# A gated cross-attention and mixture-of-experts block: another order of four layer-norm and key groups on VectorE and GpSimd

### What is the reference?

```python
def xattn(x, y):                       # x: layer-normed rows, y: context
    Q = x @ Wq + bq
    K = y @ Wk + bk
    V = y @ Wv + bv
    K_hat = cos(K @ Wr + br)
    probs = softmax(Q @ K_hat.T, axis=-1)          # per batch
    return probs @ V

def moe(x):                            # 8 experts, top 2, capacity 256, H = 512
    w, idx = top_k(softmax(x @ Wg), 2) # weights divided by their sum
    for e in range(8):
        out += combine[:, e] * (gelu(x @ W1[e] + b1[e]) @ W2[e] + b2[e])
    return out

x = x + tanh(g_xattn) * xattn(layernorm(x), ctx)
x = x + tanh(g_ffn)   * moe(layernorm(x))
```

### What does the change do?

GpSimd takes each group's fraction right after that group's inverse deviation; VectorE normalises and rounds group 0 ahead of the statistics of group 1, rounds group 1 and copies the first queries ahead of normalising group 1, and takes the statistics of groups 2 and 3 later. The calls are the same ones; their order alone differs.

```diff
             inv_std1(0)
+            fraction(0)
             inv_std1(1)
-            fraction(0)
+            fraction(1)
             inv_std1(2)
-            fraction(1)
+            fraction(2)
             inv_std1(3)
-            fraction(2)
             fraction(3)
...
             dve.wait_ge(consts_ready, CONSTS)
             stats_x(0)
-            stats_x(1)
             normalise(0)
             round_turns(0)
+            stats_x(1)
+            round_turns(1)
+            copy_q(0)
+            normalise(1)
             stats_x(2)
-            normalise(1)
-            round_turns(1)
+            round_turns(2)
             stats_x(3)
-            copy_q(0)
-            round_turns(2)
             normalise(2)
             round_turns(3)
             copy_q(1)
```

### What did one profiled run look like?

How to read it: one execution, slowest core, us unless ns; L and a number is a source line. 1 busy time by engine, 2 the same in 40 slices (tenths; PEclk the granted TensorE clock), 3 DMA queues, 4 the chain that set the end, 5 groups by cost and what they waited for, 6 DMA issues and landing times.

```text
span 120.0 us, 1861 instructions
## 1 busy us (share of the span) xinstructions
PE 86.7 (72%) x563; PEld 65.8 (55%) x563; DVE 51.0 (43%) x228; ACT 54.8 (46%) x136; POOL 77.8 (65%) x125
## 2 busy tenths in 40 slices
PE   4599998699999899784997999995919199000000
PEld 1248654478799887633336988893819097000000
DVE  0058999757889979489201313213021212020000
ACT  0376795966999785450002476447250607000000
POOL 7535999932955578751367787777878581818280
PEclk9999999999999999999589999999999999955555
DMA  2999999931111121065112114223233322222222
GB/s 60 259 307 371 344 332 333 334 95 46 49 46 44 46 88 47 3 186 157 34 46 68 48 46 39 51 24 66 27 45 45 45 22 22 22 22 22 22 22 22
DMA packets 16074, 11.73 MB, mean 98 GB/s; under 512 B 1217, under 2 KB 14146, under 8 KB 16066
## 3 DMA queue, kind: packets, MB, share of 16 engines
q1 hardware_dynamic: 12674, 9.00, 24.7%
q0 software_dynamic: 2816, 2.16, 13.2%
q10 hardware_dynamic: 576, 0.46, 1.7%
HBM read 8.28 MB, written 3.34 MB: 97 GB/s over the span
## 4 chain that ended last, share of the span: by engine, by line
POOL 26%; PE 22%; DMA 19%; issue 12%; DVE 11%; ACT 4%; POOLq 2%; SPq 1%; DVEq 0%
POOL out L414 12%; DMA out<-ys,scatter_at 11%; DMA x_in<-in_x 6%; PE bank L743 5%; PE bank L725 5%; PE bank L627 4%; POOL frac L305 4%; POOL xe L393 3%; POOL rstd L293 3%; PE bank L616 3%; PE bank L605 2%; DMA xe<-x_rows,gather_at 2%; ACT probs L482 2%; POOLq L53 2%; DVE x L811 2%
## 5 line engine op out<-in xcount | busy, mean ns | idle before, releaser
L414 POOL DMA_INDIRECT out<-ys,scatter_at x16 | 25.3, 1580 | 12.2 <-DVE ys L975 6.4
L531 ACT ACTIVATE hid<-bank,keys_in 128x256 f32<-128x256 f32 x32 | 13.2, 470 | 30.5 <-PE bank L725 30.4
L393 POOL DMA_INDIRECT xe<-x_rows,gather_at x16 | 15.8, 988 | 8.9 <-DMA x_rows<-rows 4.3
L975 DVE SCALAR_TENSOR_TENSOR ys<-bank,xe,weighed_b 128x128 f32<-128x128 f32 x16 | 4.9, 346 | 26.6 <-DMA out<-ys,scatter_at 21.9
L743 PE MATMUL bank<-w,hid 128*128 128x128 f32 x128 | 16.0, 278 | 0.2 <-ACT hid L531 0.2
L725 PE MATMUL bank<-xeT,w 128*128 128x256 f32 x64 | 15.2, 380 | 0.6 <-DVE xeT L966 0.6
L743 PEld LDWEIGHTS bank<-w,hid 128*128 128x128 f32 x128 | 14.9, 192 | 1.3 <-issue 1.0
L587 PE MATMUL bank<-warm_up,ones 128*128 128x128 f16 (+1 forms) x72 | 14.2, 335 | 1.5 <-POOL warm_up L267 1.5
L725 PEld LDWEIGHTS bank<-xeT,w 128*128 128x128 f32 x64 | 11.5, 190 | 2.1 <-issue 0.8
L587 PEld LDWEIGHTS bank<-warm_up,ones 128*128 128x128 f16 x72 | 6.5, 113 | 5.8 <-issue 2.7
L966 DVE COPY xeT<-bank 128x256 f32<-128x256 f32 x8 | 3.4, 425 | 14.2 <-PE bank L715 14.2
(11 more groups left out here) (116 smaller groups left out, 162.6 us busy)
## 6 DMA issues: line engine op xcount, KB each, us to landing
w<-in_W SPq DMA_DIRECT2D x4, 512.0 KB, 7.7
w<-in_W SPq DMA_DIRECT2D x8, 256.0 KB, 7.0
x_rows<-rows SPq DMA_DIRECT2D x2, 544.0 KB, 3.4
x_in<-in_x SPq DMA_DIRECT2D x4, 256.0 KB, 7.1
out<-x SPq DMA_DIRECT2D x8, 128.0 KB, 1.8
yT<-in_ctxT SPq DMA_DIRECT2D x3, 256.0 KB, 7.3
b_all<-in_b SPq DMA_DIRECT2D x1, 512.0 KB, 8.0
yT<-in_ctxT ACTq DMA_DIRECT2D x1, 256.0 KB, 4.5
```

Of the source, the lines that this page charges most:

```text
L393: pool.indirect_dma_start(out=xe[:, j, :], out_offset=None, in_=x2_rows[:, :], in_offset=bass.IndirectOffsetOnAxis(ap=gather_at[:, j:j + 1 ...
L414: pool.indirect_dma_start(out=out[:, :], out_offset=bass.IndirectOffsetOnAxis(ap=scatter_at[:, j:j + 1], axis=0), in_=ys[:, e % 2, j % ST, ...
L531: last = act.activation(hid[:, e % 2, c, :], up_bank[e % 2][c // 2][:, c % 2 * CAPACITY:(c % 2 + 1) * CAPACITY], ACT.Gelu_apprx_tanh, bias ...
```

### What were the times without the change?

| | |
|---|---|
| time, median of 3 runs | 121.96 us (121.63 to 122.64) |
| span of the profiled execution | 120.0 us |
| TensorE (PE) busy | 86.7 us, 72% |
| VectorE (DVE) busy | 51.0 us, 43% |
| ScalarE (ACT) busy | 54.8 us, 46% |
| GpSimd (POOL) busy | 77.8 us, 65% |

### What did the forecast say?

The bound was the chain of waits through GpSimd: from 14.9 us, VectorE's 0.7, 1.1 and 1.2 give 17.9, and GpSimd's 5.5 ends the fourth fraction 2.8 us later. Nearly all of that at the end: 124.8 us, range 123.5 to 125.8.

### What happened to the run time?

Run time went up by 2.8%.

| | before | changed |
|---|---|---|
| time, median of 4 each | 122.30 us (121.63 to 123.12) | 125.86 us (125.24 to 126.42) |
| ratio, 95% interval | | 1.028 (1.0204 to 1.0356) |
| a second measurement, median of 4 of the changed kernel and of 11 of the kernel before | 121.84 us (121.29 to 123.17) | 125.58 us (125.29 to 125.70), ratio 1.0313 (1.027 to 1.0356) |
| span of the profiled execution | 120.0 us | 123.5 us, in the second 123.6 us |
| DVE busy | 51.0 us | 51.6 us |

The kernel became slower by about 3.6 us, with the same work on both engines.

A forecast was written before the change was run, and what follows sets the result against it.

The forecast's parts named there:

- The change fills the idle stretch with the normalising of group 0: VectorE before the statistics of group 1: its 1.43 us idle stretch, waiting for rows of x, takes group 0's normalising.
- The early group 0 does not bring the query matmul forward: TensorE works without a gap up to the first query matmul's end at 14.90 us, so normalising group 0 earlier gains nothing.
- VectorE runs dry from 12.4 to 14.9 us: VectorE, ahead of the copy of the first queries, stands from about 12.4 us until the query matmul ends at 14.9.
- The fourth fraction ends at 23.4 us, 2.8 later: GpSimd's last fraction ends at 23.4 us instead of 20.63, behind the late statistics of group 2.
- The terms behind the copy: From 14.9 us: copy 0.7, normalising group 1 1.1, statistics of group 2 1.2, then GpSimd's deviations and fractions 5.5 us.
- VectorE and ScalarE keep up with that: Up to the fourth fraction at 23.4 us, neither VectorE nor ScalarE was expected to fall behind GpSimd; no size given.
- Nearly the whole 2.8 at the end: Behind the fourth fraction all is one chain, so nearly all its 2.8 us delay reaches the kernel's end.

### Why was the prediction right, and by how much it was off?

The prediction was 124.8 us (123.5 to 125.8), slower, worked out from 121.96 us for the kernel before. Measured were 125.86 and, a second time, 125.58 us against 122.30 and 121.84 us. As it stands, 125.86 is 0.06 us above the range; but the kernel before was also 0.34 us longer in that comparison, and the ratio of 1.028 makes 125.4 us of 121.96. The direction and the mechanism came out, and the size near the upper end.

**The main cause.** VectorE takes its instructions in the order written. In the new order it copies the first queries ahead of normalising group 1 and ahead of the statistics of group 2, and it stands for the matmul that makes those queries: 1.85 us in one trace, 2.72 us in another. The statistics of group 2 then end at 17.7 us instead of 13.1, GpSimd has nothing to do for 2.35 us, and the last fraction, the last cosine and the first softmax all come about 2.55 us later. The number that shows it: with that one statistics call moved ahead of the wait and nothing else changed, the time fell from 125.58 to 123.05 us in the same comparison (ratios to the kernel before 1.0313 and 1.0104). The Trainium skill, PSUM — Partial Sum Buffer, section "Engine vs sequencer instructions", says that the queues of ScalarE, VectorE and GpSimd are strictly first in, first out; the trace agrees, as statistics of rows that had long landed stood 1.85 us behind a copy that could not start.

**"The change fills the idle stretch with the normalising of group 0": half right.** VectorE finished normalising group 0 0.76 us earlier, but it first stood 1.50 us for the inverse deviation from GpSimd. That wait is not in the prediction.

**"The early group 0 does not bring the query matmul forward": right.** Group 0 was normalised at 10.8 instead of 11.56 us, and the matmul ended at 14.65 instead of 14.90 us; in the second trace of the changed kernel it ended at 15.23 us. TensorE had other matmuls in between without a gap.

**"VectorE runs dry from 12.4 to 14.9 us": right in kind.** It stood from 12.84 to 14.69 us, and in the second trace for 2.72 us up to 15.27.

**"The fourth fraction ends at 23.4 us, 2.8 later": right.** Its two traces have 23.18 and 23.75 us, 2.55 and 3.12 later. The terms behind the copy were 0.7, 1.1 and 1.2 us and then 5.5 us on GpSimd; measured from 14.69 us, the statistics ended at 17.66 us, 2.97 us later, and GpSimd took 5.43 us from 17.75 to 23.18. What varies is the start of it, the end of the query matmul.

**"VectorE and ScalarE keep up with that": only just.** Before the last two cosines ScalarE copies the turned rows of group 2, and it stood 2.46 us for them. It then took both cosines one behind the other, and the last one started at 23.22 us, 0.04 us behind the fourth fraction. So a second road, through the late normalising of groups 1 and 2, was as long as the one that the prediction added up. With group 2's statistics moved ahead of the copy, this second road is what is left: the fourth fraction ended at 21.54 us, and the last cosine still only at 22.52, 1.2 us later than before.

**"Nearly the whole 2.8 at the end": the term that was too small.** The difference of the medians is 3.6 and 3.7 us, 0.8 and 0.9 more than forecast. In the first trace of the changed kernel the part from the first exponential to the end of the span takes 98.34 us (123.5 less 25.16) where it took 97.39 before (120.0 less 22.61). Most of these 0.95 us are in one place. The first up-projection of the experts ran in a stretch with a lower granted clock; its eight matmuls took 3.57 us:

```profile
66.84 3.57 PE L725 MATMUL bank<-xeT,w 128*128 128x256 f32 x8 [0.61 <-DVE xeT L966]
```

```profile
66.00:68.00 2.00, 1.39 (x5) 0.76 0.30 70
68.00:70.00 2.00, 2.00 (x6) 0.50 0.26 63
```

The second fence is the table by stretches: the stretch, us of it, TensorE busy (count), granted clock, DMA share, GB/s. From 68 to 70 us the granted clock was 0.50, which is 1.2 GHz of 2.4. TensorE had stood for 1.65 us just before, waiting for the first gather; in the second trace it stood for 1.67 us and the clock stayed at 1.00 from 64 to 72 us, so the standstill alone doesn't account for the fall. In the kernel before, the same eight matmuls took 1.97 us, and its lowest granted clock of this part (0.50 from 58 to 60 us) fell on fill-in matmuls, before the first gathered rows were there. So the first scatter had to wait for its rows:

```profile
71.90 0.95 POOL L393 DMA_INDIRECT xe<-x_rows,gather_at  x1 [0.30 <-issue]
74.03 1.63 POOL L414 DMA_INDIRECT out<-ys,scatter_at  x1 [1.18 <-DVE ys L975]
```

That idle time was 0.30 us in the kernel before, so 0.88 us were lost there. But this does not explain the extra in general. In the second trace of the changed kernel the same matmuls took 1.97 us and the first scatter did not wait (0.30 us), and it was as long: there the first stage lost 3.12 us and the rest 0.48 (97.87 against 97.39), all of it behind the first scatter. Four other orders that were tried took 97.44 to 98.18 us for this part, so it varies from trace to trace, and the kernel before has the shortest. Whether the extra 0.8 us belongs to the change at all stays open.

**GpSimd's order.** The prediction gave it no part in the loss. Alone it costs 2.1% (124.42 beside 122.11 us), because fraction 0 then stands ahead of the inverse deviation that normalising group 1 waits for. With VectorE's new order it costs nothing (with GpSimd's old order back, 125.96 to 126.29 us), since normalising group 1 stands for the query matmul in any case. Its wait comes back once the copy is out of the way: with the copy alone put back behind the statistics of group 2 the time was 124.09 us, still 1.7% above the kernel before.

### What carries over to other kernels?

An idle stretch on an engine is filled for nothing if the engine stands for something else a little later. Before an instruction is moved up in an in-order engine's program, look at when its input is there in the trace of the kernel before, and at what stands behind it: here a copy that never waited at 15.86 us became a wait when the engine came to it at 12.84 us, and it held up statistics that fed GpSimd, through which the chain of waits of this stage ran. Put the work that feeds the engine on that chain ahead of any wait that can't be shortened: here that was worth 2.5 us of 3.7.

### What was not expected of the hardware?

One VectorE instruction lasted four times as long as its neighbours, beside a running GpSimd instruction. In the changed kernel normalising group 2 took 2.16 us, where 1.1 is usual:

```profile
19.21 2.16 DVE L776 TENSOR_SCALAR xn<-x_in,mv,rstd 128x128 f32<-128x128 f32 x4
```

```profile
L776 DVE TENSOR_SCALAR xn<-x_in,mv,rstd x4: 333/334/1389, 19.2 to 21.0; 128x128 f32<-128x128 f32 x4
```

The second fence is the view by tile from 19 to 21.5 us (duration in ns: least, median, most): one of the four took 1389 ns and two or more of the others 333 or 334, and GpSimd's fraction ran from 19.25 to 20.51 us. The kernel before has it too: one of its normalising instructions took 1309 ns. The Trainium skill, SBUF — State Buffer, section "SBUF: two separate sides", says that VectorE and GpSimd share one pair of ports, which some VectorE instructions take and others don't, and that it is "an exclusive lock, not a bandwidth split". The 1389 ns beside a fraction of 1260 ns agree with one instruction waiting out the other. Another row agrees less well: with group 2's statistics moved ahead of the copy of the queries the same call began at 18.54 us, while a fraction ran from 17.59 to 18.86 us, and none of its four took over 412 ns. No run was made that kept the fraction away from the normalising, so the cause is not shown. The long one cost next to nothing in the changed kernel, though its chain of waits runs through it: the rounding behind it ended at 21.70 us and GpSimd was free for the fraction only at 21.91, and the last cosine started 0.04 us behind that fraction. With the copy alone put back behind the statistics of group 2 it fell on group 1 instead, with those statistics right behind it at 15.39 us, about 1 us later than a normalising of 1.1 us would have let them start (an estimate from 13.30 us).

The first matmuls of the kernel vary between executions although the granted clock reads 1.00 in every stretch from 4 to 14 us. The first pair of key matmuls took 2.05 and 2.04 us in the two traces of the changed kernel, twice what the same pair takes later (1.02 us). The eight value matmuls of group 0 (L572) took 1.26 us in the first trace of the changed kernel and 2.06 us in the second, where 1.05 us is what the later groups take. With the key matmuls behind them (1.02 against 1.30 us) that moves the end of the first query matmul from 14.65 to 15.23 us, although the second trace had started them 0.45 us earlier, and in the changed kernel everything behind it.
